# A chain of eight transformer layers: reciprocals, values and query transfers of latent attention, and the order of scores in two other attentions

**Profile.** One profiled execution on the slowest core, in us unless ns is written; L12 is line 12 of the kernel. 1 busy time (PEld: TensorE's weight loads), 2 busy tenths in 40 slices (PEclk: granted clock), 3 DMA queues, 4 the chain that ended last, 5 costly groups with the idle time before them and its releaser, 6 DMA issues. The chain is left out here.

```text
span 1938.1 us, 27116 instructions
## 1 busy us (share of the span) xinstructions
PE 1609.6 (83%) x9439; PEld 1283.2 (66%) x9441; DVE 1067.0 (55%) x2018; ACT 882.2 (46%) x1895; POOL 359.4 (19%) x305
## 2 busy tenths in 40 slices
PE   7489959999987899975766639759999999985866
PEld 6478846676767688873544426747878878774855
DVE  3555435446445444444566651347777777776354
ACT  3333325455444333332544422336666666657433
POOL 0035521101013245534111010211011001000400
PEclk9689979999999799987788766989999999998968
DMA  1241110000000823202443010000000000001010
GB/s 53 51 136 51 37 60 17 17 0 16 0 0 0 208 74 97 79 4 56 53 44 40 12 51 1 1 28 17 11 15 16 16 8 16 8 1 44 0 45 22
DMA packets 74939, 68.11 MB, mean 35 GB/s; under 512 B 31024, under 2 KB 66056, under 8 KB 74864
## 3 DMA queue, kind: packets, MB, share of 16 engines
q1 hardware_dynamic: 72208, 64.57, 12.8%
q0 software_dynamic: 2400, 2.30, 1.4%
q10 hardware_dynamic: 256, 0.26, 0.0%
HBM read 56.46 MB, written 1.21 MB: 30 GB/s over the span
## 5 line engine op out<-in xcount | busy, mean ns | idle before, releaser
L2125 ACT ACTIVATE diff_att_probs<-psum,diff_att_neg_max 128x512 f32<-128x512 f32 x256 | 175.2, 701 | 25.6 <-DVE diff_att_neg_max L2186 25.6
L2186 DVE TENSOR_REDUCE diff_att_neg_max<-psum 128x2 f32<-128x1024 f32 x128 | 155.6, 1217 | 38.5 <-PE psum L2023 38.4
L99 PE MATMUL psum<-fin_w_hi,fin_h_hi 128*128 128x256 f32 x352 | 108.4, 308 | 47.8 <-POOL fin_w_lo L266 47.8
L2044 PE MATMUL psum<-diff_att_v_tok,diff_att_mixed_t 128*128 128x128 f32 x1024 | 130.3, 282 | 2.7 <-ACT diff_att_mixed_t L2131 2.7
L2044 PEld LDWEIGHTS psum<-diff_att_v_tok,diff_att_mixed_t 128*128 128x128 f32 x1024 | 121.9, 195 | 14.3 <-issue 14.3
L99 PEld LDWEIGHTS psum<-fin_w_hi,fin_h_hi 128*128 128x128 f32 x352 | 74.1, 211 | 52.4 <-DVE fin_h_lo L278 50.1
L100 PE MATMUL psum<-fin_w_lo,fin_h_hi 128*128 128x256 f32 x352 | 105.8, 301 | 0.0
L101 PE MATMUL psum<-fin_w_hi,fin_h_lo 128*128 128x256 f32 x352 | 105.3, 299 | 0.0
L1576 PE MATMUL psum<-mla_att_k_feat,mla_att_q_own 128*128 128x128 f32 (+3 forms) x128 | 47.8, 454 | 66.3 <-ACT mla_att_probs L1683 61.5
L1683 ACT ACTIVATE mla_att_probs<-psum,mla_att_neg_max 128x128 f32<-128x128 f32 (+3 forms) x128 | 65.7, 528 | 73.8 <-DVE mla_att_neg_max L1735 72.5
L1206 DVE TENSOR_REDUCE gqa_neg_max<-psum 128x1 f32<-128x128 f32 (+3 forms) x128 | 56.1, 483 | 72.8 <-PE psum L1124 72.8
(11 more groups left out here) (435 smaller groups left out, 4549.6 us busy)
## 6 DMA issues: line engine op xcount, KB each, us to landing
top_wb<-top_w_dram SPq DMA_DIRECT2D x16, 384.0 KB, 4.3
golden_wb<-golden_w_dram SPq DMA_DIRECT2D x8, 512.0 KB, 4.6
top_wb<-top_w_dram SPq DMA_DIRECT2D x16, 256.0 KB, 4.0
mla_att_k_feat<-mla_att_parts SPq DMA_DIRECT2D x56, 64.0 KB
top_w_nat<-in_L_ffn_w SPq DMA_DIRECT2D x16, 192.0 KB, 2.9
top_w_nat<-in_L_ffn_v SPq DMA_DIRECT2D x16, 192.0 KB, 4.3
top_down_w<-in_L_ffn_w SPq DMA_DIRECT2D x1, 3072.0 KB, 13.1
golden_down_w<-in_L_ffn_Wd SPq DMA_DIRECT2D x1, 2048.0 KB, 8.8
```

The costliest lines, as they stand in the source:

```text
L99: nc.tensor.matmul(out, s_hi, m_hi, start=start, stop=False)
L2044: last = nc.tensor.matmul(bank[6][:, qt * P:(qt + 1) * P], mixed_t[:, u % 2, kt, qt * P:(qt + 1) * P], v_tok[:, slot, b * QT + kt, :], sta ...
L2125: last = nc.scalar.activation(probs[:, qt, m, :], bank[2 * (qt % 2) + m], ACT.Exp, bias=neg_max[:, qt, m:m + 1], accum_out=row_sum[:, qt, ...
L2186: nc.vector.tensor_reduce(neg_max[:, qt, :], psum[:, 2 * (qt % 2):2 * (qt % 2) + 2, :], AX.X, ALU.max, negate=True).then_inc(maxed, 1)
```

**Old kernel.**

- median of 3 runs: 1938.15 us (1937.72 to 1938.5)
- profiled execution: 1940.06 us
- its span, first to last instruction: 1938.1 us
- mean granted clock of PE, as a share of full speed: 0.898
- PE busy: 1609.6 us, 83% of the span, 9439 instructions
- weight loads of PE (beside PE): 1283.2 us, 66%
- DVE busy: 1067.0 us, 55%, 2018 instructions
- ACT busy: 882.2 us, 46%, 1895 instructions
- POOL busy: 359.4 us, 19%, 305 instructions

**Computes.**

```python
x = layernorm(x + linear_attention(x));       x = layernorm(x + golden_experts(x))
x = layernorm(x + grouped_attention(x));      x = layernorm(x + top8_experts(x))
x = layernorm(x + latent_attention(x));       x = layernorm(x + four_bit_ffn(x))
x = layernorm(x + differential_attention(x)); x = layernorm(x + ternary_ffn(x))
```

```python
# grouped: 16 heads of 128, 4 groups share keys and values; causal
probs = softmax(where(causal, q @ k.T * 128**-0.5, -inf));  ctx = probs @ v
# latent: 16 heads of 16; keys and values from a latent of 64, half of each head's features rotated; causal
k = concat([k_c, rope(k_r)]);  q = concat([q_c, rope(q_r)])
probs = softmax(where(causal, q @ k.T / 4, -inf));  ctx = (probs @ v) @ W_o.T
# differential: 16 heads with two score maps of 64 features each; no mask
out = (softmax(q1 @ k1.T / 8) - lam * softmax(q2 @ k2.T / 8)) @ v   # then a norm per head
```

**Change tried.** In grouped attention the four masks of a unit are issued behind the four scores; in latent attention each mask directly behind its score. In latent attention both heads' values are multiplied together, 32 products behind each other at n % 4 == 0, with one wait for `ctx_read`. The reciprocals are taken of all 128 rows of bank 6, values and sums alike, in four pieces of 128 columns: two behind the copy of a pair's next unit 0, one behind that of unit 1, one behind that of unit 2; the multiplications stand behind the copy of unit 3, and read the reciprocals of the rows of sums. After the last unit all four pieces and the multiplications follow each other. All query transfers are issued by POOL, and the semaphores are split accordingly. In differential attention score pair 2 moves behind transposes 2 and 3, so that it stands beside pair 3, and score pair 0 behind the values and the second third of the projections, beside pair 1; ACT's exponentials and DVE's row maxima of pair 2 move along.

```diff
@@ -1121,6 +1121,7 @@
                                          k_feat[:, b * SEQ:b * SEQ + (qt + 1) * P], start=True, stop=False)
+                    for qt in range(QT):
                         nc.tensor.matmul(bank[qt][:, qt * P:(qt + 1) * P], env.identb[:], env.causal[:],
@@ -1429,7 +1430,7 @@
             v_pad = at.sb("v_pad", [P, NT, HEADS, WIDE])
-            inv = at.sb("inv", [TILE, BATCH, SEQ])
+            inv = at.sb("inv", [P, SEQ])
             probs = at.sb("probs", [P, 2, QT, SEQ])
...
@@ -1493,13 +1494,9 @@
                 stage_k(sp, 1, slice(0, T), staged[1])
-                sp.wait_ge(nope_low, 4)
-                sp.wait_ge(rope_low, 4)
-                stage_q(sp, 1, 0, slice(0, T), staged[1])
                 for p in range(2, PAIRS):
                     sp.wait_ge(scores_made, (p - 1) * PUNITS * QT)
                     stage_k(sp, p, slice(0, T), staged[p % 2])
-                    stage_q(sp, p, 0, slice(0, T), staged[p % 2])
@@ -1561,54 +1558,42 @@
                         pe.wait_ge(by_tables, 4)
-                        pe.wait_ge(first_staged, 2 * STAGED)
-                    if n == 1:
-                        pe.wait_ge(first_q1_staged, STAGED)
-                    if n == 2:
-                        pe.wait_ge(staged[0], 2 * STAGED)
-                        pe.wait_ge(q1_staged[0], STAGED)
-                    if n % PUNITS == 0 and p:
-                        pe.wait_ge(staged[p % 2], (p // 2 + 1) * 2 * STAGED)
-                        pe.wait_ge(q1_staged[p % 2], (p // 2 + 1) * STAGED)
+                        pe.wait_ge(first_staged, STAGED)
+                    if n < PAIR:
+                        pe.wait_ge(first_q_staged[n], STAGED)
+                    if n == PAIR or n % PUNITS == 0 and p:
+                        pe.wait_ge(staged[p % 2], (p // 2 + 1) * STAGED)
+                        pe.wait_ge(q_staged[p % 2], (p // 2 + 1) * PAIR * STAGED)
                     for qt in range(QT):
                         if n:
                             pe.wait_ge(exped, (n - 1) * QT + (qt + 1))
                         nc.tensor.matmul(bank[qt][:, 0:(qt + 1) * P], q_own[:, p % 2, j, b * SEQ + qt * P:b * SEQ + (qt + 1) * P],
                                          k_feat[:, p % 2, b * SEQ:b * SEQ + (qt + 1) * P], start=True, stop=False)
-                    for qt in range(QT):
                         nc.tensor.matmul(bank[qt][:, qt * P:(qt + 1) * P], env.identb[:], env.causal[:],
                                          start=False, stop=True).then_inc(scores_made, 1)
 
-                def attend(p, js, done):
+                def attend(p, done):
 
                     pe.wait_ge(t_read_act, 2 * done)
                     pe.wait_ge(t_read_dve, done)
                     if p == 0:
                         pe.wait_ge(v_read, 8)
-                    elif js[0] == 0:
-                        pe.wait_ge(ctx_read, 2 * p)
-                    for j in js:
+                    else:
+                        pe.wait_ge(ctx_read, p)
+                    for j in range(PAIR):
                         for kt in range(QT):
                             for b in range(BATCH):
                                 mm = nc.tensor.matmul(bank[6][WIDE * b:WIDE * (b + 1), kt * P:SEQ], v_pad[:, b * QT + kt, PAIR * p + j, :],
                                                       probs_t[:, probs_slot(p, b, j), packed[kt]:packed[kt] + SEQ - kt * P],
                                                       start=j + kt == 0, stop=j + kt == PAIR - 1 + QT - 1)
-                    if js[-1] == PAIR - 1:
-                        mm.then_inc(ctx_made, 1)
-
-                def due(n):
-                    p = (n - 1) // PUNITS
-                    if n % PUNITS == 0 and n:
-                        return p, (0, 1) if p == 0 else (1,), n
-                    if n % 2 == 0 and n > PUNITS:
-                        return p, (0,), n
+                    mm.then_inc(ctx_made, 1)
 
                 scores(0)
                 for n in range(UNITS):
                     if n + 1 < UNITS:
                         scores(n + 1)
-                    if due(n):
-                        attend(*due(n))
+                    if n and n % PUNITS == 0:
+                        attend(n // PUNITS - 1, n)
                     elif n:
@@ -1617,7 +1602,7 @@
                     causal_transposes(nc, env, lambda qt: probs[:, n % 2, qt, :], t_made)
-                attend(*due(UNITS))
+                attend(PAIRS - 1, UNITS)
@@ -1633,11 +1618,14 @@
                     pool.wait_ge(rope_low, 2 * half + 2)
-                    stage_q(pool, 0, 1, half_cols(half), first_q1_staged if half == 0 else q1_staged[0])
-                stage_q(pool, 1, 1, slice(0, T), q1_staged[1])
+                    for j in range(PAIR):
+                        stage_q(pool, 0, j, half_cols(half), first_q_staged[j] if half == 0 else q_staged[0])
+                stage_q(pool, 1, 0, slice(0, T), q_staged[1])
+                stage_q(pool, 1, 1, slice(0, T), q_staged[1])
                 for p in range(2, PAIRS):
                     pool.wait_ge(scores_made, (p - 1) * PUNITS * QT)
-                    stage_q(pool, p, 1, slice(0, T), q1_staged[p % 2])
+                    stage_q(pool, p, 0, slice(0, T), q_staged[p % 2])
+                    stage_q(pool, p, 1, slice(0, T), q_staged[p % 2])
@@ -1667,10 +1655,6 @@
                         nc.scalar.activation(parts[:, z, 1, HIGH, cols], turned[:, z, :], ACT.Copy).then_inc(rope_high, 1)
-                    act.wait_ge(zeroed, 1)
-                    act.wait_ge(nope_low, 2 * half + 2)
-                    act.wait_ge(rope_low, 2 * half + 2)
-                    stage_q(act, 0, 0, half_cols(half), first_staged if half == 0 else staged[0])
                     act.wait_ge(v_filled, 2)
@@ -1735,16 +1719,20 @@
 
+                def invert(p, chunks):
+                    if p:
+                        dve.wait_ge(ctx_read, p)
+                    dve.wait_ge(ctx_made, p + 1)
+                    for i in chunks:
+                        nc.vector.reciprocal(inv[:, i * P:(i + 1) * P], bank[6][:, i * P:(i + 1) * P]).then_inc(inverted, 1)
+
                 def context(p):
-
                     to = p % 4 * TILE
-                    dve.wait_ge(ctx_made, p + 1)
+                    dve.wait_ge(inverted, QT * (p + 1))
                     for b in range(BATCH):
-                        nc.vector.reciprocal(inv[:, b, :], bank[6][b * WIDE + TILE:(b + 1) * WIDE]).then_inc(inverted, 1)
-                    for b in range(BATCH):
-                        dve.wait_ge(inverted, BATCH * p + b + 1)
-                        nc.vector.tensor_tensor(ctx[to:to + TILE, p // 4, b * SEQ:(b + 1) * SEQ], bank[6][b * WIDE:b * WIDE + TILE], inv[:, b, :],
-                                                ALU.mult).then_inc(ctx_read, 1)
+                        last = nc.vector.tensor_tensor(ctx[to:to + TILE, p // 4, b * SEQ:(b + 1) * SEQ], bank[6][b * WIDE:b * WIDE + TILE],
+                                                       inv[b * WIDE + TILE:(b + 1) * WIDE, :], ALU.mult)
+                    last.then_inc(ctx_read, 1)
@@ -1752,12 +1740,16 @@
                     nc.vector.tensor_copy(probs_t[:, probs_slot(*place(n)), SEQ:SEQ + 3 * P], bank[5][:, 0:3 * P]).then_inc(t_read_dve, 1)
-                    if n % PUNITS == 0 and n:
-                        context(n // PUNITS - 1)
+                    if n >= PUNITS:
+                        p = n // PUNITS - 1
+                        if n % PUNITS < 3:
+                            invert(p, ((0, 1), (2,), (3,))[n % PUNITS])
+                        else:
+                            context(p)
+                invert(PAIRS - 1, range(QT))
                 context(PAIRS - 1)
 
         finish_layer(nc, env, "fin4", DC, ctx, wo_t, out=env.out if env.last == 5 else None, whole=False)
-
@@ -2055,24 +2047,22 @@
                             context(unit - 1, (u - 1) % TURN, (2, 3))
-                        if not (last and u == TURN - 1):
-                            score_pair(unit + 1, (u + 1) % 2, 2)
                         transpose_chunk(unit, u, 2)
                         transpose_chunk(unit, u, 3)
                         if not (last and u == TURN - 1):
+                            score_pair(unit + 1, (u + 1) % 2, 2)
                             score_pair(unit + 1, (u + 1) % 2, 3)
                         if projecting:
                             if u % 2 == 1:
                                 pe.wait_ge(w_split, i * 2 + ((u + 3) // 2 + 1))
                             project(unit + 3, u + 3, 0)
-                        if not (last and u >= 2):
-                            score_pair(unit + 2, u % 2, 0)
                         context(unit, u, (0, 1))
                         if projecting:
                             if u % 2 == 1:
                                 pe.wait_ge(w_loaded[(u + 3) // 2 % 2], i * 48 + 96)
                             project(unit + 3, u + 3, 1)
```

(6 more changed lines are left out.)

6 lines of the change are left out of this document (3 added, 3 removed).

**After the run.** Faster: a run takes 3.4% less time than it did.

The changed kernel took 1871.02 us in the median (1866.62 to 1871.95, four runs), the kernel before 1937.93 (1935.46 to 1938.5, four runs): a ratio of 0.9657, 95% interval 0.9638 to 0.9675. The forecast was 1871, inside a range of 1852 to 1897. The profiled execution has a span of 1870.2, 67.9 less than before. That the sum came out almost to the microsecond is in part luck, as the terms show.

The account below looks back on a forecast made before the run. Grouped and differential attention were taken as bound by PE, latent attention by waits in turns, no engine's load. 1940.06 - 46 (latent) - 5 (grouped) - 16 (differential) = 1873 us, median about 1871, range 1852 to 1897.

Parts of the forecast that it names:

- The bound and the mechanism in latent attention: Latent attention: no engine the bound, reciprocals and multiplications delay the next maxima; a pair 18.2 us, six pairs -40.2.
- the fifth rival: Latent attention: a reciprocal's time goes by all elements, each 128x128 piece 3.37 us; +77, 1948; chance 0.02.
- DVE's run: Latent attention, each pair: DVE's copies, reciprocals, maxima and multiplications behind one another, together 12.5 us.
- The end: Latent attention, last units to the output projection's first step: 23.5 us instead of 31.88, -8.4.
- The query transfers: Latent attention, query transfers moved to POOL: +2 us at the start, zero in the loop.
- third and fourth rivals: Latent attention: queries land late, 1883, chance 0.12; GpSimd cannot keep up with 16 query transfers a pair, 1975, chance 0.03.
- Grouped attention: Masks behind the four scores: 2.38 us instead of 2.55, 0.17 in each of 32 units, -5 taken.
- the cover: Grouped attention: DVE's idle 1.78 us hides almost all of the first maximum's 1.9 later start; uncovered +4.
- Differential attention: Score pairs made adjacent: 0.7 us gross less 0.15 of waits, 0.55 in each of 30 inner units, -16.
- further saving of the neighbours: Differential attention: neighbours that close up may save as much again as the merges' 0.44 us a unit; 0.7 taken together.
- The first rival: Differential attention: the order gives next to nothing, because the 1.30 us slack hid DVE's key work; 1884, chance 0.17.
- the second rival: Better: latent attention's 4.67 us wait at the start goes and differential attention reaches -22; 1858, chance 0.08.

**Why the prediction was right, and where its terms were not.**

**The bound and the mechanism in latent attention: right.** A reciprocal's time goes by its columns (0.95 of 128x128 from PSUM, where the row that it was taken from had 0.954; the fifth rival falls with it), and the pieces lie in time in which DVE idled. The step mis-sized is DVE's run: 12.5 was the sum of single durations, the trace has 954.29 - 942.90 = 11.4, because instructions in a row overlap a little (two reciprocals 1.76, four maxima 1.61 behind a reciprocal, the next instruction 0.47 behind a copy of 0.56). With the values at 4.46 a pair is 17.0 instead of 18.2, 7.2 us over six pairs. The runs divide the 7.9 a pair: 3.7 from the form of the reciprocals (24.9 to 21.2), 0.7 from the merged values, the mask order and the moved transfers together (to 20.5), 3.5 from the place of the pieces and multiplications (to 17.0). Part of this is PE's clock, which the prediction left without a number (last section). The prediction's sum counts DVE's work and not its order; it holds for an order in which DVE never idles, and with all pieces in one unit the work is the same and the pair 3.5 longer.

**The end: right,** 24.4 for 23.5. In it PE took 5.96 for the last values, not 4.53, behind a wait of 1.52.

**The query transfers: right in the sum, for the loop and the start.** The loop gains and loses nothing; the start is a trade, earlier first score against later next ones. POOL got 144 issues and not 128: the sum 72 + 56 left out the 16 that ACT gave up. The third and fourth rivals fall: POOL's 16 issues take 7.9 us a pair and land within 7.8. No hold-up of descriptors shows, of the kind that the Trainium skill (page "SBUF — State Buffer", section "🔬 SBUF: two separate sides") describes for transfers from GpSimd's queue while VectorE runs in a mode that takes two ports. DVE's large operations in this loop read PSUM; whether that is the reason, no run tested. The Trainium skill, page "DMA: Bandwidth & Descriptors", section "Issuing engines are not separate DMA queues", says that issuing from several engines saves only the time of the issuing; a difference of zero agrees.

**Grouped attention: too large.** The term's size for inner steps was right (5.85 to 5.69, 0.17). The step that failed is the cover: "DVE idles 1.78 in this unit" was read from an inner unit and taken for all 32. At the start of a group nothing covers the later maxima; in group 0 the delay moves DVE's scalings beside POOL's work (7.19 for 5.86), and the first steps of groups 1 and 2, which meet that work anyway, lose some 0.5 to 0.7 more. Some 2 of the forecast 5 us are left, and in the two main traces one more long second step in after takes them up. After, in an inner unit:

```profile
323.32 2.33 PE L1122 MATMUL psum<-gqa_k_feat,gqa_q_feat 128*128 128x128 f32 x8
325.49 0.39 PE L1125 MATMUL psum<-causal,identb 128*128 128x128 bf16 x4
325.71 2.38 PE L1135 MATMUL psum<-gqa_probs_t,gqa_v_tok 128*128 128x512 f32 x8
```

325.71 - 323.32 = 2.39 for scores and masks, the 2.38 that was forecast against 2.55.

**Differential attention: right in sign, half too large.** Forecast 0.7 gross less 0.15 of waits; measured 0.38 and no wait. After, one unit:

```profile
1453.82 1.03 PE L2022 MATMUL psum<-ident,diff_att_mixed 128*128 128x128 f32 x8
...
1457.57 0.50 PE L2015 MATMUL psum<-diff_att_k_hi,diff_att_q_hi 64*128 64x512 f32 x2
...
1458.37 0.45 PE L2015 MATMUL psum<-diff_att_k_hi,diff_att_q_hi 64*128 64x512 f32 x2
...
1467.64 1.03 PE L2022 MATMUL psum<-ident,diff_att_mixed 128*128 128x128 f32 x8
```

The two merges save 0.15 and 0.21: two pairs apart took 1.80, adjacent 1.65 here and 1.59 in the other merge, close to the 0.22 each that the prediction read from one row. The further saving of the neighbours, taken at half as much again, is not there. That ACT's and DVE's own moves "follow PE's order and cost nothing" missed how much hangs on ACT's order: with one of the moves alone the stage is slower by 3 to 11 us. The first rival looked at the low half of the keys; the slack that mattered was ACT's.

**The sum** was right because latent attention gave 8 more and the two others 10 less than forecast, and the rest drifted by 3. Of the second rival, the higher clock in latent attention came true and the -22 in differential attention did not.

**What to carry to other kernels.**

The reciprocals here cost by columns (3.37 for 32x512, 0.95 for 128x128): spread over the partitions first, then cut and lay the pieces in the engine's idle time in each unit, where this also keeps PE from idling. A gain read in an inner unit is not had in the first units of a group, where nothing covers it; look at both, and see from runs that leave a stage unchanged how far its time moves by itself. Moves in an order written out by hand are tested together as well as one by one: two that lose alone can gain as a pair.

**What the runs showed of the hardware.**

**PE's clock often falls behind idle time here.** The granted clock over the inner pairs was 0.82 before, with an idle of some 7 us a pair, 0.83 with the pieces in one unit, 1.00 after. Before, then after:

```profile
945.12:1094.49 149.37, 102.23 (x627) 64.23 (x625) 101.10 (x144) 73.03 (x144) 19.82 (x40) 0.82 0.33 36
```

```profile
954.40:1039.80 85.40, 75.36 (x522) 53.04 (x524) 65.46 (x133) 59.11 (x121) 33.47 (x68) 1.00 0.46 58
```

In the run with all pieces in unit 0 the stretch behind the idle time had 0.55, near the lower of the two levels (1.2 of 2.4 GHz), and the same transposes 2.39 us instead of 1.31. So an idle stretch on PE can be paid twice, once as idle time and once at the lower clock behind it. The products of six inner pairs kept PE busy for 102.23 us before and those of five for 75.36 after, 17.0 and 15.1 a pair; an estimate from these rows is that up to 2 of the 7.9 us a pair are the clock's. The prediction left that without a number. The fall is not certain: behind 2.15 and 2.13 us of idle time, grouped attention's rows have 1.00 once and 0.72 once.

**DVE's scalings are held up beside POOL's splitting of weights.** The four scalings of a unit, 1.27 us alone, took 4.32 and 5.94 beside it, as the rows of grouped attention show, and the longest single one took 2.56 in the kernel before, about as long as one of POOL's operations (128x1024 in 2.39). The Trainium skill, page "SBUF — State Buffer", section "🔬 SBUF: two separate sides", says that a VectorE operation in a mode that takes two ports and a GpSimd operation lock each other out of a shared pair of ports for a whole instruction. The durations agree; in which mode the scalings ran, no trace shows, and no run here took the collision alone.
